# A soft mixture of experts at the end of a fused kernel: dispatch softmax in two parts, mixing in 96 stacked rows, residual through TensorE

### What is the reference?

```python
Xn = l2_normalize(layernorm(h))
logits = jnp.einsum('bmd,dnp->bmnp', Xn, sp)
D = jax.nn.softmax(logits, axis=1)            # dispatch: over the 640 tokens
C = jax.nn.softmax(logits.reshape(b, m, 32), axis=2)   # combine: over the 32 slots
X_tilde = jnp.einsum('bmd,bmnp->bnpd', Xn, D)
H = gelu(jnp.einsum('bnpd,ndh->bnph', X_tilde, W_down) + b_down, approximate=False)
Y_tilde = jnp.einsum('bnph,nhd->bnpd', H, W_up) + b_up
h = h + jnp.einsum('bnpd,bmnp->bmd', Y_tilde, C)
```

### What was edited?

The dispatch softmax goes in two parts with a running maximum: part 0 is exponentiated, turned, gathered and taken through the down projection with its own maximum before part 1 is there. Part 1 uses the maximum of both, and a factor per slot, the exponential of the difference of the maxima, rescales part 0's hidden row and sum when the two are merged. For the mix the combine weights and the expert outputs are laid out in 96 partitions (high, high again and low, against high, low and high again), so that one product takes the place of three. TensorE puts `h` into the mix's banks by products with the identity (`carry`), and VectorE and ScalarE copy the sums to `h` in place of the add. The diff, cut to its core:

```diff
     def first_maximum(self, dve):
         dve.wait_ge(self.s["lt"], 1)
-        self.nc.vector.tensor_reduce(self.top[:, 0:1], self.lt[:, 0:self.PARTS[0][1] * P], AX_X, ALU.max)
+        self.chain(dve, self.nc.vector.tensor_reduce(self.top[:, 0:1], self.lt[:, 0:self.PARTS[0][1] * P], AX_X, ALU.max))
+        self.nc.vector.tensor_scalar(self.nmax[:, 0:1], self.top[:, 0:1], -1.0, None, ALU.mult).then_inc(self.s["nmax"], 1)
...
+    def merge_hidden(self, dve):
+        dve.wait_ge(self.s["first_moved"], 1)
+        dve.wait_ge(self.s["down"], 2)
+        self.nc.vector.scalar_tensor_tensor(out=self.hr, in0=self.hr_first, scalar=self.rescale[:, 0:1], in1=self.down_at[1],
+                                            op0=ALU.mult, op1=ALU.add).then_inc(self.s["merged"], 1)
...
     def mix(self, pe):
...
         for n, (first, stop) in enumerate(self.DRAWN):
             for t in range(first, stop):
-                out, cols = self.ps[:, n, (t - first) * DIM:(t - first + 1) * DIM], slice(t * P, (t + 1) * P)
-                for i, (lhs, rhs) in enumerate(((self.ct_hi, self.yr_hi), (self.ct_hi, self.yr_lo), (self.ct_lo, self.yr_hi))):
-                    last = self.nc.tensor.matmul(out, lhs[:, cols], rhs, start=i == 0, stop=i == 2)
+                last = self.nc.tensor.matmul(self.mixed_at(n)[:, t - first], self.ct[stack, t * P:(t + 1) * P], self.yr[stack],
+                                             start=False, stop=t == stop - 1, skip_group_check=True)
             last.then_inc(self.s["mixed"], 1)
+
+    def carry(self, pe, tiles):
+        for t in tiles:
+            n = next(n for n, (first, stop) in enumerate(self.DRAWN) if first <= t < stop)
+            first = self.DRAWN[n][0]
+            self.nc.tensor.matmul(self.mixed_at(n)[:, t - first], self.ident, self.h[:, t, :], start=t == first, stop=False,
+                                  skip_group_check=True)
...
-    def exp_dispatch(self, act):
-        act.wait_ge(self.s["nmax"], 1)
-        self.nc.scalar.activation(self.ed, self.lt[:, 0:NTOK], ACT.Exp, bias=self.nmax, accum_out=self.rs).then_inc(self.s["exped"], 1)
+    def exp_dispatch(self, act, part):
+        first, stop = self.PARTS[part]
+        cols = slice(first * P, stop * P)
+        act.wait_ge(self.s["nmax"], part + 1)
+        self.nc.scalar.activation(self.ed[:, cols], self.lt[:, cols], ACT.Exp, bias=self.nmax[:, part:part + 1],
+                                  accum_out=self.sums[:, part:part + 1]).then_inc(self.s["exped"], 1)
+
+    def exp_rescale(self, act):
+        self.nc.scalar.activation(self.rescale, self.top[:, 0:1], ACT.Exp, bias=self.nmax[:, 1:2]).then_inc(self.s["rescaled"], 1)
+
+    def move_first_down(self, act):
+        act.wait_ge(self.s["down"], 1)
+        self.nc.scalar.activation(self.hr_first, self.down_at[0], ACT.Copy).then_inc(self.s["first_moved"], 1)
...
+    def again_combine(self, act, part):
...
+        self.nc.scalar.activation(self.ct[self.STACK[1], cols], self.ct[self.STACK[0], cols],
+                                  ACT.Copy).then_inc(self.s["ct_again"], 1)
```

The new order of calls on TensorE, and then on ScalarE and VectorE:

```diff
                     if k == FUSED:
                         experts.turn(pe, 0)
                         experts.slot_logits(pe, 0)
+                        experts.row_logits(pe, 0, range(0, 2))
                     if k == LAST_Y:
-                        experts.row_logits(pe, 0)
-                keep_warm(SPARE_FUSED, 10)
+                        experts.row_logits(pe, 0, range(2, TILES - 1))
+                experts.turn_dispatch(pe, 0)
+                keep_warm(SPARE_FUSED, 2)
+                experts.gather(pe, 0)
+                keep_warm(SPARE_FUSED, 4)
                 experts.turn(pe, 1)
                 experts.slot_logits(pe, 1)
-                experts.row_logits(pe, 1)
+                experts.row_logits(pe, 1, range(TILES - 1, TILES))
+                experts.down(pe, 0)
                 experts.turn_combine(pe, 0)
-                keep_warm(SPARE_CONTENTS, 4)
-                experts.turn_dispatch(pe)
-                keep_warm(SPARE_LOGITS, 1)
-                experts.gather(pe)
+                keep_warm(SPARE_CONTENTS, 1)
+                experts.turn_dispatch(pe, 1)
+                experts.gather(pe, 1)
                 experts.turn_combine(pe, 1)
-                experts.down(pe)
-                keep_warm(SPARE_LOGITS, 1)
+                experts.down(pe, 1)
+                experts.carry(pe, range(0, 2))
                 experts.turn_hidden(pe)
-                keep_warm(SPARE_LOGITS, 1)
+                experts.carry(pe, range(2, 3))
                 experts.up(pe)
-                keep_warm(SPARE_LOGITS, 2)
+                experts.carry(pe, range(3, TILES))
                 experts.mix(pe)
...
+                experts.exp_dispatch(act, 0)
                 experts.exp_combine(act, 0)
+                experts.all_of_contents(act)
                 experts.store_turned(act, 2)
-                experts.exp_dispatch(act)
+                experts.exp_dispatch(act, 1)
+                experts.exp_rescale(act)
                 experts.exp_combine(act, 1)
+                experts.move_first_down(act)
                 experts.warm_gelu(act)
                 experts.high_combine(act, 0)
                 experts.first_of_contents(act)
                 experts.high_combine(act, 1)
                 experts.hidden(act)
+                experts.again_combine(act, 0)
+                experts.again_combine(act, 1)
                 experts.high_outputs(act)
+                experts.move_to_h_too(act, 1)
...
+                experts.dispatch(dve, 0)
+                experts.normalize(dve, 2)
                 experts.divide_combine(dve, 0)
-                experts.normalize(dve, 2)
                 experts.maximum(dve)
                 experts.shift_combine(dve, 1)
-                experts.dispatch(dve)
+                experts.dispatch(dve, 1)
+                experts.invert_sum(dve)
+                experts.rest_of_contents(dve)
                 experts.divide_combine(dve, 1)
-                experts.rest_of_contents(dve)
+                experts.merge_hidden(dve)
                 experts.low_combine(dve, 0)
+                experts.mask_hidden(dve)
                 experts.low_combine(dve, 1)
-                experts.mask_hidden(dve)
                 experts.low_outputs(dve)
-                for n in range(len(experts.DRAWN)):
-                    experts.add_to_h(dve, n)
+                experts.move_to_h(dve, 0)
+                experts.move_to_h(dve, 2)
```

More of the change, by code:

```diff
@@ L1217 @@
     DRAWN = ((0, 2), (2, 4), (4, TILES))
+    MIXED = (0, 1, 4)
+    STACK = tuple(slice(n * NP_, (n + 1) * NP_) for n in range(3))
     def __init__(self, nc, ex, rows, slots, ps, h, ident, att, out, sem):
@@ L1224, in __init__ @@
         self.dt, self.cl = rows.take(TILES, NP_), rows.take(TILES, NP_)
-        self.xd, self.ht = rows.take(2, NP_), rows.take(2, NP_)
+        self.ht = rows.take(2, NP_)
+        self.xd = slots.take(2, 2, NP_)
         self.bn, self.st, self.root = rows.take(6), rows.take(TILES, 2), rows.take(2, TILES)
@@ L1229, in __init__ @@
         self.ed = slots.take(NTOK)[self.SLOTS]
[L1230 to L1233, removed]
+        self.ct, self.yr = slots.take(NTOK, dt=BF16), slots.take(DIM, dt=BF16)
+        self.hr, self.hr_first = (slots.take(self.HALL)[self.SLOTS] for _ in range(2))
+        self.top, self.nmax, self.sums = (slots.take(2)[self.SLOTS] for _ in range(3))
+        self.rescale, self.rs, self.warm = (slots.take(1)[self.SLOTS] for _ in range(3))
         self.ps = ps
@@ L1241, in __init__ @@
         self.ct_at = [ps[self.SLOTS, 3, 0:self.PARTS[0][1] * P], ps[self.SLOTS, 2, 2 * P:3 * P]]
-        self.down_at, self.up_at = ps[self.SLOTS, 6, 256:256 + self.HALL], ps[self.SLOTS, 6, 0:DIM]
+        self.down_at = [ps[self.SLOTS, 6 + n, 256:256 + self.HALL] for n in range(2)]
+        self.up_at = ps[self.SLOTS, 6, 0:DIM]
         self.ht_at = [ps[:, 7, 256:256 + NP_], ps[0:self.REST, 7, 256 + NP_:256 + 2 * NP_]]
-        names = ("pads chain aggr var roots norm turned xt_ready lt lc nmax exped rrec dturned dt_ready xtilde xd_first xd_rest "
-                 "cshift cexp cready cturned ct_hi_ready ct_lo_ready down hid hturned ht_ready up yr_hi_ready yr_lo_ready "
-                 "mixed added out_done").split()
+        names = ("pads chain aggr var roots norm turned xt_ready lt lc nmax exped rescaled rrec dturned dt_ready xtilde xd_first xd_rest "
+                 "cshift cexp cready cturned ct_hi_ready ct_again ct_lo_ready down first_moved merged hid hturned ht_ready up yr_hi_ready yr_again yr_lo_ready "
+                 "mixed moved_by_vector moved_by_scalar out_done").split()
         self.s = {n: sem("ff_" + n) for n in names}
@@ L1306, in maximum @@
         self.chain(dve, self.nc.vector.tensor_reduce(self.top[:, 1:2], self.lt[:, self.PARTS[1][0] * P:NTOK], AX_X, ALU.max))
-        self.nc.vector.tensor_scalar(self.nmax, self.top[:, 1:2], self.top[:, 0:1], -1.0, ALU.max,
```

(129 more changed lines are left out.)

### Where does the old version spend its time?

One profiled execution on the slowest core, in us unless ns is written; L12 is line 12 of the kernel. 1 busy time (PEld: TensorE's weight loads), 2 busy tenths in 40 slices (PEclk: granted clock), 3 DMA queues, 4 the chain that ended last, 5 costly groups with the idle time before them and its releaser, 6 DMA issues.

```text
span 348.9 us, 7544 instructions; the slowest of 8 cores (344.9 to 348.9 us)
## 1 busy us (share of the span) xinstructions
PE 327.8 (94%) x2769; PEld 233.9 (67%) x2769; DVE 263.2 (75%) x549; ACT 268.2 (77%) x454; POOL 183.7 (53%) x188
## 2 busy tenths in 40 slices
PE   0899999989999999999999999999999999899996
PEld 0776886678778776665667666676676666564864
DVE  1799979979757886899968788687977789554432
ACT  4999999968659988888798888978889887701340
POOL 4000400027999798999876657566666666410000
PEclk9999999999999999999999999999999999999895
DMA  7999979769000122212211213122121123220001
GB/s 174 309 327 339 324 200 336 250 158 303 18 0 2 27 45 47 44 26 48 48 34 36 45 26 63 29 47 47 23 48 35 36 46 54 39 47 0 0 2 56
DMA packets 41012, 32.61 MB, mean 93 GB/s; under 512 B 34128, under 2 KB 35344, under 8 KB 40720
## 3 DMA queue, kind: packets, MB, share of 16 engines
q1 hardware_dynamic: 40976, 32.14, 34.5%
HBM read 23.77 MB, written 0.49 MB: 70 GB/s over the span
## 4 chain that ended last, share of the span: by engine, by line
PE 79%; DVE 7%; issue 6%; ACT 4%; DMA 1%; POOL 1%; POOLq 0%; SPq 0%; DVEq 0%; ACTq 0%
PE banks L849 33%; PE banks L248 10%; PE banks L522 4%; PE banks L812 3%; PE banks L260 3%; PE banks L420 2%; PE banks L829 2%; PE banks L830 2%; PE banks L831 2%; PE banks L798 2%; PE banks L801 2%; PE banks L800 2%; PE banks L799 2%; PE banks L802 2%; DVE large L217 2%
## 5 line engine op out<-in xcount | busy, mean ns | idle before, releaser
L849 PE MATMUL banks<-large,sources 128*128 128x384 bf16 x720 | 128.6, 331 | 1.8 <-DVE sources L1038 1.8
L934 ACT ACTIVATE sources<-banks,fixed 64x384 f32<-64x384 f32 x160 | 106.7, 667 | 19.2 <-PE banks L812 16.9
L849 PEld LDWEIGHTS banks<-large,sources 128*128 128x128 bf16 x720 | 66.6, 96 | 50.2 <-issue 2.0
L1114 POOL TENSOR_TENSOR sources<-sources 128x384 bf16<-128x384 f32 x80 | 69.5, 873 | 42.4 <-ACT sources L934 41.9
L1107 POOL TENSOR_TENSOR heads<-heads,fixed 128x6 f32<-128x6 f32 x40 | 56.6, 1414 | 8.8 <-DVE heads L999 8.8
L248 PE MATMUL banks<-large 128*128 128x384 bf16 (+1 forms) x252 | 45.6, 337 | 11.5 <-ACT large L179 11.0
L248 PEld LDWEIGHTS banks<-large 128*128 128x128 bf16 (+1 forms) x252 | 30.6, 132 | 23.2 <-issue 13.1
L999 DVE TENSOR_REDUCE heads<-heads 128x6 f32<-128x390 f32 x40 | 22.3, 557 | 26.7 <-ACT heads L921 26.7
L660 POOL TENSOR_TENSOR large<-large 128x768 bf16<-128x768 f32 (+1 forms) x26 | 39.8, 1547 | 4.4 <-DVE fixed L341 4.4
L317 POOL TENSOR_TENSOR fixed<-fixed 128x2 f32<-128x2 f32 (+1 forms) x3 | 1.3, 433 | 64.6 <-DVE fixed L332 64.6
L1027 DVE TENSOR_TENSOR sources<-sources 128x384 bf16<-128x384 f32 x40 | 23.5, 587 | 8.6 <-ACT sources L944 8.5
(11 more groups left out here) (172 smaller groups left out, 637.4 us busy)
## 6 DMA issues: line engine op xcount, KB each, us to landing
large<-in_wf SPq DMA_DIRECT2D x24, 384.0 KB, 9.1
large<-in_tok_w SPq DMA_DIRECT2D x9, 576.0 KB, 13.5
sources<-in_wq_t SPq DMA_DIRECT2D x1, 3072.0 KB, 27.2
large<-in_x SPq DMA_DIRECT2D x6, 384.0 KB, 13.0
kv_weights<-in_kv_w SPq DMA_DIRECT2D x1, 1536.0 KB, 23.6
sources<-sources SPq DMA_TRANSPOSE x40, 2.8
large<-in_wo SPq DMA_DIRECT2D x1, 576.0 KB, 12.6
fixed<-in_bf SPq DMA_DIRECT2D x1, 384.0 KB, 16.5
```

The costliest lines, as they stand in the source:

```text
L849: last = self.nc.tensor.matmul(self.ps_y[:, half, 0:self.HC], lhs, rhs[:, c, half * self.HC:(half + 1) * self.HC], start=c == 0 and n == 0 ...
L934: last = self.nc.scalar.activation(self.phi[sign * DH:(sign + 1) * DH, k % 2, :, head, :], self.turned_at(k)[rows, 0:self.PAIRS * P].rearr ...
L1114: self.nc.gpsimd.tensor_tensor(self.phi_lo[:, k % 2, :, head], self.phi[:, k % 2, :, head], self.phi_hi[:, k % 2, :, head], ALU.subtract). ...
```

### How long did it take before?

| | |
|---|---|
| time before, median of 3 runs | 350.62 us (350.5 to 350.67) |
| the profiled execution's own time | 350.65 us |
| its span, on the slowest core (core 4) | 348.9 us |
| spans of cores 0 to 7 | 346.3, 346.3, 348.6, 347.0, 348.9, 344.9, 347.6, 346.6 us |
| mean granted TensorE clock of cores 0 to 7 | 0.991, 0.998, 0.982, 0.986, 0.980, 0.999, 0.983, 0.994 |
| busy on core 4: TensorE, ScalarE, VectorE, GpSimd | 327.8, 268.2, 263.2, 183.7 us |
| granted clock of core 4 at 334 to 338, 338 to 343, 343 to 349 us | 1.00, 0.55, 0.50 |

### What was expected?

Bound: the serial tail after attention on core 4, between TensorE, ScalarE and VectorE. Sum: -1.2 - 1.7 + 0.6 + 0.4 + 1.1 = -0.8 us, giving 349.8 us, between 347.9 and 351.6.

### What happened to the run time?

Change in run time: +1.3%.

| | before | after |
|---|---|---|
| median | 350.56 us (349.71 to 350.67, 4 runs) | 355.48 us (354.68 to 356.19, 4 runs) |
| profiled execution: time, span of its slowest core | 350.65, 348.9 us (core 4) | 355.05, 353.3 us (core 0) |
| shortest span of a core, its mean granted clock | 344.9 us, 0.999 (core 5) | 346.2 us, 1.000 (core 2) |
| longest span of a core, its mean granted clock | 348.9 us, 0.980 (core 4) | 353.3 us, 0.970 (core 0) |

The kernel became slower: the ratio is 1.0132, with a 95% interval of 1.0104 to 1.0161. That is 4.9 us. The shortest span grew by only 1.3 us, the longest by 4.4 us.

A forecast was written before the change was run, and what follows sets the result against it.

The forecast's parts named there:

- the slowest core runs the end of the chain at the lower clock: Tail after the attention: core 4 ends the chain at the lower of TensorE's two clocks, so matmul columns count double there.
- the way to the other side: Low clock on part 0's gather and warm products before the last tile's turn doubles their 2.5 us: 352.0 us; slower 0.28.
- the last tile's turn was to slip by 0.6 us: Last tile's turn on core 4: added TensorE work ahead outweighs an earlier output projection, so it starts about 0.6 us later.
- about as forecast (5.7): Last tile's turn to part 1's down product: about 5.7 us instead of 6.9, as most gather work moves ahead; 1.2 us less.
- The merge costs 0.40 us, as forecast: Between down and Gelu: merging the two parts adds 0.4 us.
- 1.7 were forecast: Mix: fifteen matmuls in 2.58 us become five near 0.9 us, copies replace serial adds; together about 1.7 us less.
- 4.0 were forecast: Five float32 carries at 0.8 us each on the low clock, replacing four warm products; net cost about 1.1 us.
- The output projection was to end 0.8 us sooner: End of the output projection on core 4: perhaps 0.8 us sooner, because half of the row logits come earlier.
- Cores at full clock were to lose 0.6 us: Cores at full clock: less gain on the mix, slower by some 0.6 us, but with 2 to 4 us of slack.

### Why was the prediction wrong?

The main cause of the 4.9 us is TensorE's clock. Behind the split dispatch it falls to its lower level at about 331 us on some cores, and the slowest core of the profiled execution did the rest of its tail up to the mix at 1.2 GHz. Adding ten warm-up products (spare products that only keep TensorE busy) to the changed kernel, and nothing else, took it from 355.48 to 351.1 us; taking twelve away from the kernel before, and nothing else, took that from 350.5 to 354.02 us.

What in the split brings the fall is known in part. The change left six warm-up products where ten had stood in one row, and it put a wait into TensorE's list there, up to 1.1 us for the exponential of the first four tiles. Four more products ahead of this place alone took the changed kernel to 352.0 us, six more behind it only to 354.67 us. The wait alone isn't the condition: four cores had it and two of them kept the clock, while core 0, the slowest, lost the clock without it. Whether fewer products alone would do isn't shown.

The step that failed is the one that took the clock of each stage as a property of the stage. The prediction said that the slowest core runs the end of the chain at the lower clock, and then summed the stages as core 4 before had shown them: the last tile's turn, logits and gather at full clock, down and up at half. After the change the half-clock stretch began 7 us earlier, at about 331.6 us on core 0 against 338.5 on core 4 before. The prediction did name a low-clock stretch on part 0's gather and the warm-up products behind it as the way to the other side, at 352.0 us (349.8 and the 2.5 us it named are 352.3), but it let only these double. On core 0 the gather was hardly touched (1.55 us against 1.46 on core 2), and the stretch went from about 332 to about 349 us.

A second step failed as well: the last tile's turn was to slip by 0.6 us, and it slipped by 1.9 us on the slowest core (331.27 to 333.18) and by 1.8 us at full clock. The sum counted part 0's gather and four warm-up products ahead of it, 2.5 us. It put at nothing what stands ahead of that gather: the turn of part 0's dispatch weights, two more warm-up products and TensorE's waits. From the end of the attention's last product to the start of the gather this is 1.5 us on core 0 (328.68 to 330.19), and 2.0 us on core 2 with its wait of 1.06 us for the exponential (327.31 to 329.28).

Point by point, at the full clock, where the terms can be read apart from it. Core 5 before and then core 2 after, both at 1.00 up to the mix and through it:

```profile
329.70 0.44 PE L1367 MATMUL banks<-ident,kv_weights 128*128 128x128 f32 x2 [0.64 <-DVE kv_weights L1296]
...
336.57 0.48 PE L1415 MATMUL banks<-ex_wd,kv_weights 128*32 128x192 f32 x2 [0.27 <-ACT kv_weights L1472]
...
340.29 1.39 PE L1441 MATMUL banks<-large 32*128 32x192 bf16 x15 [0.24 <-DVE large L1353]
```

```profile
328.37 0.43 PE L1418 MATMUL banks<-ident,large 32*128 32x32 f32 x4 [1.06 <-ACT large L1495]
...
331.54 0.38 PE L1389 MATMUL banks<-ident,kv_weights 128*128 128x128 f32 x2
...
337.34 0.51 PE L1443 MATMUL banks<-ex_wd,large 128*32 128x192 f32 x2
...
338.30 0.40 DVE L1350 SCALAR_TENSOR_TENSOR large<-large,banks 32x192 f32<-32x192 f32 x1 [1.23 <-PE banks L1446]
...
341.87 0.57 PE L1471 MATMUL banks<-large 96*128 96x192 bf16 x5 [0.16 <-issue]
```

| stage | at full clock: before, after | difference | slowest cores: before, after | difference |
|---|---|---|---|---|
| start of the last tile's turn | 329.70, 331.54 | +1.8 | 331.27, 333.18 | +1.9 |
| from there to the (last) down product | 6.87, 5.80 | -1.1 | 6.87, 8.75 | +1.9 |
| from there to the mix | 3.72, 4.53 | +0.8 | 5.35, 7.05 | +1.7 |
| from there to the end of the span | 4.61, 4.33 | -0.3 | 5.41, 4.32 | -1.1 |
| sum | | +1.3 | | +4.4 |

- From the last tile's turn to the last down product it takes 5.8 us at full clock, about as forecast (5.7), against 6.87 in the old order. On core 0 after the change the same stage took 8.75 us, as it ran at 0.50 to 0.57 of the clock.
- The merge costs 0.40 us, as forecast.
- The five mix products took 0.58 us on core 0, and the mix with the copies 1.18 us, against 2.58 and 2.98 us before with fifteen products and the adds; 1.8 us gained where 1.7 were forecast. That the size came out is luck: it was forecast for the lower clock, and on core 0 the clock had just come back at about 348.9 us. At full clock on both sides the products went from 1.39 to 0.57 us. The forecast also left out the three stores behind the copies, which end 0.7 us later behind the last copy than they did behind the last add, so that from the mix to the end of the span 1.1 us are gained on the slowest cores and 0.3 at full clock.
- Five float32 carries took 1.65, 1.01 and 1.56 us on core 0, 4.2 us, where 4.0 were forecast. With the mix, the carries and the copies alone the kernel took 350.99 us, ratio 1.0003: gain and cost cancel.
- The output projection was to end 0.8 us sooner and ended no sooner on the slowest core (328.68 against 328.37). Four warm-up products ahead of the last tile's turn took 1.81 us there, at the falling clock, instead of 1.0.
- Cores at full clock were to lose 0.6 us: those with a mean clock of 0.998 and more have a median span of 346.55 us (2 cores) after and 345.2 us (53 cores) before, so about 1.3 us.

So about 1.3 us are the work, and the remaining 3.6 of 4.9 us go with the clock. This split is a subtraction and rests on few cores, but the traces agree: the slowest core is 7.1 us behind an undisturbed one after the change and was 4.0 us behind one before, 3.1 of the 4.4 us. That the clock carries the larger part is shown by the runs with warm-up products added and taken away.

The trace shows two levels: core 0's granted clock was 1.00 at 331.0 to 331.5 us and 0.50 from 332.0 to 348.5, and its first carries took 1.65 us where core 2 took 0.92. The Trainium skill says in "TensorE: Matmul & The Clock Gate", Part 1: The HAM clock gate, that "the default state is throttled, and activity releases the throttle". The two runs above agree in their direction, as products added brought the clock back and products taken away lost it.

### What carries over to other kernels?

Where a kernel holds TensorE's clock up with spare products, they belong to the schedule: a reorder that moves or drops some has to be priced with the clock free to change in every later stage, on the worst of the cores, and not by the stages' old clocks. Test it cheaply by adding spare products into the new waits, and by taking some from the old kernel; if the first makes it faster and the second slower, and the granted clock moves with them, the clock is the cause. A stage that came out shorter has to be compared at the same clock: the fifteen products of the mix against five were 2.58 against 0.58 us on the slowest cores and 1.39 against 0.57 us at full clock. And a trade of many short bf16 products for a few float32 ones at a serial end may be worth nothing, as here (350.99 against 350.51 us).

### What was not expected of the hardware?

The busy share of TensorE does not tell which core loses the clock. Between 325 and 331 us core 1 of the changed kernel was busy 4.94 of 6.00 us, and its clock was 0.53 in the next 6 us. Core 3 of the kernel before was busy 4.88 of 6.00 us and kept 1.00 there. Core 2 of the changed kernel was busy 4.94 us like core 1, with the same program, and kept 1.00 as well. Nor does a busy TensorE get the clock back at once: with six warm-up products more behind the last tile's turn, core 1 was busy 6.00 of 6.00 us from 331 to 337 and again from 337 to 343 us, at 0.50 in both. Which core it hits changes from execution to execution: the slowest cores in the four executions of the changed kernel were 0, 3, 6 and 1, with mean clocks of 0.964 to 0.975, so the time of the slowest of eight met such a core each time (354.68 to 356.19 us).
